# Three 128x1024 additions a step moved from GpSimd to VectorE in the front of an adaLN and mixture-of-experts kernel

## The chip, the cores and the metric

The kernel runs on one core of a Trainium2 chip. The metric is the device time of one execution, in microseconds (us); lower is better. Engines are named as in the profile: PE is TensorE's matmul side and PEld its weight loads, DVE is VectorE, ACT is ScalarE, POOL is GpSimd, SP is SyncE, whose queue (SPq) issues the regular DMAs.

## The reference

B = 16 batches of T = 512 tokens with D = 256 values, all in float32. A transformer block with six modulation vectors per batch, made from a condition vector:

```python
mod = (_silu(c) @ wmod).reshape(B, 6, 1, -1)
sa, ca, ga, sb, cb, gb = (mod[:, i] for i in range(6))
ga = (2 * (ga >= 0) - 1) * jnp.maximum(jnp.abs(ga), 0.25)      # gb likewise
h = _layernorm(x) * (1 + ca) + sa
q, k, v = split(h @ Wqkv + bqkv);  q, k = q / norm(q), k / norm(k)
x = x + ga * ((q * sum_over_tokens(k * v)) @ Wout + bout)
h = _layernorm(x) * (1 + cb) + sb
x = x + gb * (experts(h) + bias)
```

`experts` sends each token to its two best of 8 experts (softmax over `h @ router_w`, top 2), with a capacity of 1024 tokens per expert and choice; each expert is `gelu(xe @ w1) @ w2` with 1024 hidden values, weighted by the token's score.

## The kernel before, in words

The kernel has two blocks. The front, `attend_and_route`, does everything up to the routing and writes every token's row to a buffer in DRAM (`expert_in`), sorted by expert. The second block, `experts`, reads that buffer in 32 blocks of 512 tokens and does the experts' products; nothing in it is changed.

The front is a software pipeline over 16 batches. A batch is held as [128 partitions, J = 4 tokens, 256], so a tensor of a batch is 128x1024. Each engine runs a list of stages, written out by hand as pairs (stage, offset): in step n the stage works on batch n + offset (`pipeline` and `step`). The steps run from -3 to 17, an engine's own order is exactly its list, and engines wait for one another through a semaphore per product. Stage by stage, for what the change touches:

- VectorE, in the order of its list (lines 1061 to 1069): `logits_out` (L964, L970), `best` (L977), `best_no` (L983, L987), `chosen_out` (L993, a tensor_tensor of 128x8 values with both inputs in SBUF), `marks` (L1000), all for batch n-1; four kv products `kv_tile` for batch n+1 (L862, from PSUM and SBUF), between them `h_rest` (L853) for n+2 and `q_rest` (L871) for n; the rank operations for n-1 (L1023 to L1057, among them `rank_own` at L1031, with both inputs in SBUF); the token's weights (L1008 to L1016); `scaled` (L959), which writes h2c = xn2 x (1 + cb) for n-1; then `last_shifted` (L945) and `last_residual` (L952), which do something for the last batch only; the first norm's sums for n+3 (L814, L823, L838); `attended` (L907), which writes x1 for n from PSUM, rq and xg; the second norm's sums (L914, L921); `gated_weights` (L889) and so on.
- GpSimd, in the order of its list: `residual` for n-1 (L373, resid = x1 + the gated expert bias), `x_gated` for n+1 (L382, xg = x + the gated output bias), `shifted` for n-1 (token numbers L390 and L392, then L396, h2 = h2c + sb), `scatter` for n-1 (L360, eight indirect DMAs that write 128 rows each to `expert_in`). `residual` waits for x1, `x_gated` for x and the bias row to be loaded and for x1 two batches earlier, `shifted` for h2c and for the scatters two batches earlier.
- TensorE: turning xn for n+2 (L611), four kv tiles for n+1 (L623 to L628, into two PSUM buffers, so the third tile waits for the first kv product of VectorE), ranks (L708 to L713), the lengths of q (L666, one column wide), output (L679 to L681), the kv sums for n+1 (L656, one column wide), turning x1 for n (L690, which waits for `attended`), the query product for n+1 (L640 to L642), the router product for n (L698).
- SP, in `ahead(n)`: it stores resid of n-1 (L261) once `residual` is done, then loads x of n+4 (L246) and its bias row (L256) once `x_gated` has read the old ones, then the gates of n+2 (L251) once `shifted` and `residual` have read theirs. The queue is in order.

xg, resid and h2 have two buffers each (h2 a third for the last batch), x1 and h2c one, x three.

Of the kernel before, what the change touches and what calls it, by code (L numbers as in the profile page):

```python
# [9 lines left out]
ALU = mybir.AluOpType  # L10
# [3 lines left out]
P = 128  # L14
B, T, D = 16, 512, 256
J = T // P
C = D // P
E, K = 8, 2
# [12 lines left out]
GB, CB, SB, GA, GBBIAS, GABOUT = range(GATES)  # L31
# [40 lines left out]
def attend_and_route(nc, sb, ps, sem, x_rows, Wqkv, bqkv, Wout, bout, router_w, ffn_bias, cond, wmod,  # L72
# [35 lines left out]
    xt = sb("xt", [P, 3, J, D])  # L108
    gates = sb("gates", [P, 3, ROW_GATES, D])
    bout_gate = sb("bout_gate", [P, 3, D])  # L110
# [23 lines left out]
    xg = sb("xg", [P, 2, J, D])  # L134
    x1 = sb("x1", [P, J, D])
    resid = sb("resid", [P, 2, J, D])
# [6 lines left out]
    h2c = sb("h2c", [P, J, D])  # L143
    abs_gate, sign_gate = h2c[0:B, 0:2], h2c[0:B, 2:4]
    h2 = sb("h2", [P, 3, J, RW])
# [38 lines left out]
    resid_out = [sem("resid_out0"), sem("resid_out1")]  # L184
    x_in = [sem(f"x_in{t}") for t in range(3)]
    gates_in = [sem(f"gates_in{t}") for t in range(3)]
    bout_in = [sem(f"bout_in{t}") for t in range(3)]
    scattered = [sem("scattered0"), sem("scattered1")]
# [9 lines left out]
    s = {n: sem(n) for n in names}  # L198
# [3 lines left out]
    def after(engine, name, count):  # L202


        if not isinstance(count, int):
            engine.wait_ge(s[name], count)
        elif count > 0:
            engine.wait_ge(s[name], min(count, B))

    def h2_of(m, par):  # L210

        return h2[:, 2] if m == B - 1 else h2[:, par]
# [6 lines left out]
    def step(stages, n, i, par):  # L219
        for stage, off in stages:  # L220
            m = n + off
            if isinstance(m, int) and not 0 <= m < B:
                continue
            stage(m, i + (par + off) // 2, (par + off) % 2)

    def pipeline(engine, stages, *setups):


        for n in range(-3, B + 2):
            for at, setup in setups:  # L230
                if n == at:
                    setup()
            step(stages, n, n // 2, n % 2)

    with nc.Block() as block:
# [89 lines left out]
        @block.gpsimd  # L325
        def _(pool):
            pool.memset(ident[:, :], 0.0)
            pool.memset(ident_b[:, :], 0.0)
            pool.memset(before_b[:, :], 1.0).then_inc(s["ident0"], 1)
            pool.wait_ge(s["ident0"], 1)  # L330
            for m in (ident, ident_b):
                pool.affine_select(out=m[:, :], in_=m[:, :], compare_op=ALU.not_equal, fill=1.0,
                                   base=0, pattern=[[-1, P]], channel_multiplier=1)

            pool.affine_select(out=before_b[:, :], in_=before_b[:, :], compare_op=ALU.is_gt, fill=0.0,
                               base=0, pattern=[[1, P]], channel_multiplier=-1).then_inc(s["ident1"], 1)
            pool.memset(ones_b[:, :], 1.0)
            pool.memset(ones_f[:, :], 1.0)
            pool.memset(eps_col[:, :], EPS)
            pool.memset(seen[:, :], 0.0)  # L340
            pool.memset(far[:, :, :], float(2 * ROWS))
            pool.memset(choice_base[:, :, 0], 0.0)
            pool.memset(choice_base[:, :, 1], float(CAP))
            pool.iota(expert_no[:, :], pattern=[[1, E]], base=0, channel_multiplier=0,
                      allow_small_or_imprecise_dtypes=True).then_inc(s["consts0"], 1)
            pool.memset(zeros[:, :, :], 0.0).then_inc(s["zeros_ready"], 1)
            pool.wait_ge(s["zeros_ready"], 1)
            pool.memset(zeros[:, :, D + TOK].bitcast(U32), NOTOK).then_inc(s["zeros_ready"], 1)

            def scatter(m, i, par):  # L350
                if m < 2:
                    pool.wait_ge(zeros_out[m], 16 * ZSTORES // 2)
                pool.wait_ge(s["ids_ready"], m + 1)
                pool.wait_ge(s["h2_ready"], m + 1)
                pool.wait_ge(s["w1_ready"], m + 1)
                pool.wait_ge(s["row_ready"], m + 1)
                for j in range(J):
                    for k in range(K):
                        at = row[:, par, j * K + k:j * K + k + 1]
                        pool.indirect_dma_start(out=expert_in,  # L360
                                                out_offset=bass.IndirectOffsetOnAxis(ap=at, axis=0),
                                                in_=h2_of(m, par)[:, j], in_offset=None,
                                                bounds_check=ROWS - 1, oob_is_err=False
                                                ).then_inc(scattered[par], 16)

            def residual(m, i, par):

                if isinstance(m, int) and m == B - 1:
                    return
                pool.wait_ge(s["x1_ready"], m + 1)  # L370
                if not isinstance(m, int) or m > 1:
                    pool.wait_ge(resid_out[par], 16 * i)
                pool.tensor_tensor(resid[:, par], x1[:, :, :],  # L373
                                   gates[:, m % 3, GBBIAS].unsqueeze(1).broadcast_to([P, J, D]),
                                   ALU.add).then_inc(s["resid_ready"], 1)

            def x_gated(m, i, par):

                pool.wait_ge(x_in[m % 3], 16 * (m // 3 + 1))
                pool.wait_ge(bout_in[m % 3], 16 * (m // 3 + 1))  # L380
                after(pool, "x1_ready", m - 1)
                pool.tensor_tensor(xg[:, par], xt[:, m % 3],  # L382
                                   bout_gate[:, m % 3].unsqueeze(1).broadcast_to([P, J, D]),
                                   ALU.add).then_inc(s["xg_ready"], 1)

            def shifted(m, i, par):

                if 1 < m < B - 1:
                    pool.wait_ge(scattered[par], 16 * J * K * i)
                pool.iota(h2_of(m, par)[:, :, D + TOK].bitcast(U32), pattern=[[1, J]], base=T * m,  # L390
                          channel_multiplier=J)
                pool.memset(h2_of(m, par)[:, :, D + SEL].bitcast(U32), GATES * m + GB).then_inc(s["ids_ready"], 1)  # L392
                if m == B - 1:
                    return
                pool.wait_ge(s["h2c_ready"], m + 1)
                pool.tensor_tensor(h2[:, par, :, 0:D], h2c[:, :, :],  # L396
                                   gates[:, m % 3, SB].unsqueeze(1).broadcast_to([P, J, D]),
                                   ALU.add).then_inc(s["h2_ready"], 1)

            pipeline(pool, [(residual, -1), (x_gated, 1), (shifted, -1), (scatter, -1)])  # L400
            for par in (0, 1):
                pool.wait_ge(scattered[par], 16 * J * K * B // 2)

# [319 lines left out]
        def _(dve):  # L723
# [215 lines left out]
                                  router_sums[:, 1, m].unsqueeze(1).broadcast_to([P, J, E]),  # L939
                                  ALU.add).then_inc(s["rlog_ready"], 1)  # L940

            def last_shifted(m, i, par):
                if isinstance(m, int) and m == B - 1:
                    dve.wait_ge(s["h2c_ready"], B)
                    dve.tensor_tensor(h2_of(m, par)[:, :, 0:D], h2c[:, :, :],  # L945
                                      gates[:, m % 3, SB].unsqueeze(1).broadcast_to([P, J, D]),
                                      ALU.add).then_inc(s["h2_ready"], 1)

            def last_residual(m, i, par):
                if isinstance(m, int) and m == B - 1:  # L950
                    dve.wait_ge(resid_out[par], 16 * i)
                    dve.tensor_tensor(resid[:, par], x1[:, :, :],  # L952
                                      gates[:, m % 3, GBBIAS].unsqueeze(1).broadcast_to([P, J, D]),
                                      ALU.add).then_inc(s["resid_ready"], 1)

            def scaled(m, i, par):
                dve.wait_ge(s["xn2_ready"], m + 1)
# [94 lines left out]
            def rows_out(m, i, par):  # L1052
                dve.wait_ge(s["rowf_ready"], m + 1)
                if not isinstance(m, int) or m > 1:
# [7 lines left out]
                           (h_rest, 2), (kv_tile(1), 1), (q_rest(0), 0), (kv_tile(2), 1), (q_rest(1), 0),  # L1062
                           (kv_tile(3), 1), (second_rest, 1), (router_parts, 1), (router_rows, 0), (ranks_out, -1), (own_ranks, -1), (rank_sums, -1), (row_parts, -1),
                           (row_sums, -1), (rows_out, -1), (share_sums, -1), (first_weight, -1), (second_weight, -1),
                           (scaled, -1), (last_shifted, -1), (last_residual, -1),
                           (norm1_stats((0, 1, 2, 3)), 3), (norm1_mean, 3), (norm1_shift, 3),
                           (attended, 0), (norm2_stats, 0), (norm2_mean, 0), (sums_out, 1), (gated_weights, 1),
                           (norm2_shift, 0), (logit_rest, 0), (gated_rest, 1)],
# [300 lines left out]
```

## Time and profile before

| | |
|---|---|
| time, median of 3 runs | 1233.86 us (1233.73, 1233.86, 1243.32) |
| the profiled execution | 1244.97 us, span from first to last instruction 1242.9 us |
| mean granted TensorE clock | 0.941 |
| busy over the span | PE 1131.9 (91%), DVE 664.9 (53%), ACT 562.8 (45%), POOL 692.5 (56%) |
| chain that ended last | PE 61%, all other engines about 0% |
| front | to about 470 us; the experts block starts its first load at 469.98 us |
| landing of a load of x | 3.7 us (median of 16) |

All times in the rows below are from the profiled execution, and the time around its span is 2.07 us. "Busy" counts an instruction from its start to its end; consecutive starts on VectorE lie a little closer than the durations, as one starts before the last is written.

### The profile page before, as it was taken

What the parts mean: (1) busy time and instruction counts of PE and PEld (TensorE: products, weight loads), DVE (VectorE), ACT (ScalarE), POOL (GpSimd) and SP (SyncE); (2) the same over time, 40 slices, a digit from 0 to 9 for tenths busy, and PEclk for the clock granted to TensorE, in tenths of its full rate; (3) what the DMA queues carried; (4) which work ended last, traced back from release to release, by engine and by line L of the source; (5) the groups of instructions that cost most, each with busy time, mean ns of one, the idle gap of its engine ahead of it and who ended that gap; (6) DMA issues with size and microseconds to landing.
All of it is one profiled execution on the core that took longest, in us unless ns stands there. A gap on an engine that the chain in (4) does not pass through costs nothing.

```text
span 1242.9 us, 19294 instructions
## 1 busy us (share of the span) xinstructions
PE 1131.9 (91%) x7158; PEld 1009.6 (81%) x7158; DVE 664.9 (53%) x1505; ACT 562.8 (45%) x901; POOL 692.5 (56%) x675
## 2 busy tenths in 40 slices
PE   7988888888888836999999999999999999999995
PEld 5876777777777835999999999999999999999995
DVE  6677777777777753443453453444444444443332
ACT  4564554556454515444443443443443453453340
POOL 1245445557445776245755755755755755755645
PEclk9898888889888967999999999999999999999998
DMA  8963322323342225132342242242242242222212
GB/s 310 373 235 106 108 94 94 124 100 133 115 141 74 99 97 201 51 133 80 99 160 80 95 160 81 97 157 85 93 160 86 93 159 88 91 93 89 94 56 72
DMA packets 53116, 150.94 MB, mean 121 GB/s; under 512 B 11029, under 2 KB 21608, under 8 KB 50976
## 3 DMA queue, kind: packets, MB, share of 16 engines
q1 hardware_dynamic: 28448, 83.10, 19.1%
q0 software_dynamic: 24576, 66.62, 15.5%
q8 instruction: 57, 0.93, 0.3%
q14 instruction: 35, 0.29, 0.1%
HBM read 91.12 MB, written 59.34 MB: 121 GB/s over the span
## 4 chain that ended last, share of the span: by engine, by line
PE 61%; DMA 0%; DVE 0%; issue 0%; ACT 0%; POOL 0%; POOLq 0%
PE ps_y L1266 10%; PE ps_y L1268 10%; PE ps_y L1267 10%; PE ps_h L1252 10%; PE ps_h L1254 10%; PE ps_h L1253 10%; PE ps_x L1238 2%; DMA xin<-expert_in 0%; DVE xT_lo L1290 0%; ACT xT_hi L1195 0%; POOL out_dram L1165 0%; DVE y L1316 0%; DVE y L1323 0%; POOLq L1165 0%
## 5 line engine op out<-in xcount | busy, mean ns | idle before, releaser
L1305 DVE TENSOR_TENSOR g_lo<-g,g_hi 128x1024 fp32r<-128x1024 f32 x128 | 156.9, 1226 | 408.8 <-ACT g_hi L1214 408.8
L1210 ACT ACTIVATE g<-ps_h 128x1024 f32<-128x1024 f32 x128 | 131.2, 1025 | 412.7 <-PE ps_h L1254 412.7
L1266 PE MATMUL ps_y<-w_hi,g_hi 128*128 128x256 f32 x1024 | 291.6, 285 | 0.7 <-issue 0.7
L1268 PE MATMUL ps_y<-w_hi,g_lo 128*128 128x256 f32 x1024 | 288.5, 282 | 0.0
L1267 PE MATMUL ps_y<-w_lo,g_hi 128*128 128x256 f32 x1024 | 287.9, 281 | 0.0
L1165 POOL DMA_INDIRECT out_dram<-y,ids x128 | 136.7, 1068 | 207.6 <-DVE y L1323 173.8
L1252 PE MATMUL ps_h<-xT_hi,w_hi 128*128 128x512 f32 x512 | 203.1, 397 | 2.5 <-DVE xT_lo L1290 2.5
L1254 PE MATMUL ps_h<-xT_hi,w_lo 128*128 128x512 f32 x512 | 202.5, 396 | 0.0
L1253 PE MATMUL ps_h<-xT_lo,w_hi 128*128 128x512 f32 x512 | 202.1, 395 | 0.0
L1266 PEld LDWEIGHTS ps_y<-w_hi,g_hi 128*128 128x128 f32 x1024 | 192.9, 188 | 4.9 <-issue 0.8
L1267 PEld LDWEIGHTS ps_y<-w_lo,g_hi 128*128 128x128 f32 x1024 | 193.1, 189 | 4.3
L1268 PEld LDWEIGHTS ps_y<-w_hi,g_lo 128*128 128x128 f32 x1024 | 192.7, 188 | 0.0
L1158 POOL DMA_INDIRECT so_far<-out_dram,ids x128 | 148.3, 1159 | 62.8 <-issue 34.4
L1150 POOL DMA_INDIRECT gb<-gates_dram,ids x128 | 154.2, 1205 | 38.5 <-issue 33.9
L360 POOL DMA_INDIRECT expert_in<-h,row x128 | 125.7, 982 | 49.6 <-issue 38.0
L1214 ACT ACTIVATE g_hi<-g 128x1024 fp32r<-128x1024 f32 x128 | 135.8, 1061 | 4.1
L1254 PEld LDWEIGHTS ps_h<-xT_hi,w_lo 128*128 128x128 f32 x512 | 96.7, 189 | 22.7
L1252 PEld LDWEIGHTS ps_h<-xT_hi,w_hi 128*128 128x128 f32 x512 | 96.8, 189 | 19.8 <-issue 2.8
L1253 PEld LDWEIGHTS ps_h<-xT_lo,w_hi 128*128 128x128 f32 x512 | 97.1, 190 | 17.2
L396 POOL TENSOR_TENSOR h<-h2c,gates 128x1024 f32<-128x1024 f32 x15 | 35.5, 2365 | 127.5 <-DVE h2c L959 127.5
L623 PE MATMUL ps_kv<-wqkv_hi,hT_hi 128*128 128x512 f32 x128 | 60.8, 475 | 36.7 <-DVE kv L862 36.7
L1316 DVE SCALAR_TENSOR_TENSOR y<-ps_y,share,gb 128x256 f32<-128x256 f32 x128 | 61.3, 479 | 16.2 <-PE ps_y L1268 16.2
(176 smaller groups left out, 1841.8 us busy)
## 6 DMA issues: line engine op xcount, KB each, us to landing
expert_in<-zeros SPq DMA_DIRECT2D x16, 1040.0 KB, 14.3
xin<-expert_in SPq DMA_DIRECT2D x32, 520.0 KB, 3.6
w_raw<-in_L_ffn_w SPq DMA_DIRECT2D x16, 1024.0 KB, 5.8
gates<-gates_dram SPq DMA_DIRECT2D x16, 640.0 KB, 3.9
xt<-in_L_attn_x SPq DMA_DIRECT2D x16, 512.0 KB, 3.7
out_dram<-resid SPq DMA_DIRECT2D x16, 512.0 KB, 2.6
bout_gate<-gates_dram SPq DMA_DIRECT2D x16, 128.0 KB, 3.7
expert_in<-h,row POOLq DMA_INDIRECT x128, 2.5
```

Source lines behind the costliest of these rows:

```text
L1150: pool.indirect_dma_start(out=gb[:, m % 2, j], out_offset=None, in_=gates_dram, in_offset=index(m, j, SEL)).then_inc(gb_in[m % 2], 16)
L1158: pool.indirect_dma_start(out=so_far[:, m % 2, j], out_offset=None, in_=out_flat, in_offset=index(m, j, TOK), bounds_check=B * T - 1, oob_ ...
L1165: pool.indirect_dma_start(out=out_flat, out_offset=index(m, j, TOK), in_=y[:, m % 2, j], in_offset=None, bounds_check=B * T - 1, oob_is_er ...
L1210: act.activation(g[:, q % 2], ps_h[:, q % 2], ACT.Gelu_apprx_tanh).then_inc(g_ready, 1)
L1214: act.activation(g_hi[:, m % 2, 2 * q:2 * q + 2], g[:, q % 2], ACT.Copy).then_inc(ghi_ready, 1)
L1252: pe.matmul(to, w1_hi[:, w, c, fs], xT_hi[:, par, c], start=(c == 0), stop=False)
L1253: pe.matmul(to, w1_hi[:, w, c, fs], xT_lo[:, par, c], start=False, stop=False)
L1254: last = pe.matmul(to, w1_lo[:, w, c, fs], xT_hi[:, par, c], start=False, stop=(c == C - 1))
L1266: pe.matmul(to, g_hi[:, par, f, rows], w2_hi[:, w, f], start=(f == 0), stop=False)
L1267: pe.matmul(to, g_hi[:, par, f, rows], w2_lo[:, w, f], start=False, stop=False)
L1268: last = pe.matmul(to, g_lo[:, par, f, rows], w2_hi[:, w, f], start=False, stop=(f == FC - 1))
L1305: dve.tensor_tensor(g_lo[:, m % 2, 2 * q:2 * q + 2], g[:, q % 2], g_hi[:, m % 2, 2 * q:2 * q + 2].bitcast(F32), ALU.subtract).then_inc(glo ...
```

## The change

The three additions are taken from GpSimd's list and put into VectorE's, between `scaled` and the first norm's sums, for all batches; the two stages that did this for the last batch go. GpSimd's list keeps the token numbers and the scatters.

```diff
@@ gpsimd
-            def residual(m, i, par):
-                ...
-            def x_gated(m, i, par):
-                ...
-                after(pool, "x1_ready", m - 1)
-                ...
-            def shifted(m, i, par):
-
+            def labelled(m, i, par):
                 if 1 < m < B - 1:
                     pool.wait_ge(scattered[par], 16 * J * K * i)
                 pool.iota(h2_of(m, par)[:, :, D + TOK].bitcast(U32), pattern=[[1, J]], base=T * m,
                           channel_multiplier=J)
                 pool.memset(h2_of(m, par)[:, :, D + SEL].bitcast(U32), GATES * m + GB).then_inc(s["ids_ready"], 1)
-                ...
-            pipeline(pool, [(residual, -1), (x_gated, 1), (shifted, -1), (scatter, -1)])
+            pipeline(pool, [(labelled, -1), (scatter, -1)])
@@ vector
-            def last_shifted(m, i, par):
-                ...
-            def last_residual(m, i, par):
-                ...
+            def x_gated(m, i, par):
+                dve.wait_ge(x_in[m % 3], 16 * (m // 3 + 1))
+                dve.wait_ge(bout_in[m % 3], 16 * (m // 3 + 1))
+                dve.tensor_tensor(xg[:, par], xt[:, m % 3],
+                                  bout_gate[:, m % 3].unsqueeze(1).broadcast_to([P, J, D]),
+                                  ALU.add).then_inc(s["xg_ready"], 1)
+
+            def shifted(m, i, par):
+                dve.wait_ge(s["h2c_ready"], m + 1)
+                if 1 < m < B - 1:
+                    dve.wait_ge(scattered[par], 16 * J * K * i)
+                dve.tensor_tensor(h2_of(m, par)[:, :, 0:D], h2c[:, :, :],
+                                  gates[:, m % 3, SB].unsqueeze(1).broadcast_to([P, J, D]),
+                                  ALU.add).then_inc(s["h2_ready"], 1)
+
+            def residual(m, i, par):
+                dve.wait_ge(s["x1_ready"], m + 1)
+                if m > 1:
                     dve.wait_ge(resid_out[par], 16 * i)
+                dve.tensor_tensor(resid[:, par], x1[:, :, :],
+                                  gates[:, m % 3, GBBIAS].unsqueeze(1).broadcast_to([P, J, D]),
+                                  ALU.add).then_inc(s["resid_ready"], 1)
@@
-                           (scaled, -1), (last_shifted, -1), (last_residual, -1),
+                           (scaled, -1), (shifted, -1), (residual, -1), (x_gated, 1),
                            (norm1_stats((0, 1, 2, 3)), 3), (norm1_mean, 3), (norm1_shift, 3),
```

## Rows read from the trace of the kernel before

**Rows 1.** Busy time by stretch in the front; columns: us, then each engine.

```profile
core 0: us, PE busy (x) PEld busy (x) DVE busy (x) ACT busy (x) POOL busy (x), PEclk, DMA share, GB/s
200.00:240.00 40.00, 32.48 (x192) 27.52 (x190) 31.32 (x88) 21.39 (x58) 20.43 (x18) 0.87 0.30 108
```

**Rows 2.** Timeline of VectorE in one step; start, duration, what, idle before.

```profile
217.39 1.66 DVE L907 SCALAR_TENSOR_TENSOR x<-ps_qo,rq,xg 128x256 f32<-128x256 f32 x4
...
226.32 0.19 DVE L964 TENSOR_TENSOR scaled_log<-ps_s,rs 128x32 f32<-128x32 f32 x1 [2.06 <-PE ps_s L698]
...
227.96 4.83 DVE L993 TENSOR_TENSOR chosen<-top_no 128x8 f32<-128x8 uint32 x1
```

**Rows 3.** Timeline of GpSimd in the same step.

```profile
228.03 2.43 POOL L373 TENSOR_TENSOR resid<-x,gates 128x1024 f32<-128x1024 f32 x1
230.39 2.36 POOL L382 TENSOR_TENSOR xg<-xt,bout_gate 128x1024 f32<-128x1024 f32 x1
```

**Rows 4.** All instructions of line 993; duration in ns, shortest/median/longest.

```profile
L993 DVE TENSOR_TENSOR chosen<-top_no x16: 166/4820/5351, 66.5 to 449.4; 128x8 f32<-128x8 uint32 x16
```

**Rows 5.** Timeline of VectorE in the step from 269.87 us.

```profile
269.87 1.22 DVE L959 TENSOR_TENSOR h2c<-xn,gates 128x1024 f32<-128x1024 f32 x1
271.01 1.40 DVE L814 BATCH_NORM_STATS2 st<-xt 128x6 f32<-128x256 f32 x4
...
273.71 1.66 DVE L907 SCALAR_TENSOR_TENSOR x<-ps_qo,rq,xg 128x256 f32<-128x256 f32 x4
...
281.03 0.19 DVE L964 TENSOR_TENSOR scaled_log<-ps_s,rs 128x32 f32<-128x32 f32 x1 [0.45 <-PE ps_s L698]
...
291.14 1.22 DVE L959 TENSOR_TENSOR h2c<-xn,gates 128x1024 f32<-128x1024 f32 x1
```

**Rows 6.** Timeline of VectorE at the last batch.

```profile
452.39 1.22 DVE L959 TENSOR_TENSOR h2c<-xn,gates 128x1024 f32<-128x1024 f32 x1
453.65 1.22 DVE L945 TENSOR_TENSOR h<-h2c,gates 128x1024 f32<-128x1024 f32 x1
454.79 1.23 DVE L952 TENSOR_TENSOR resid<-x,gates 128x1024 f32<-128x1024 f32 x1
```

**Rows 7.** Timeline of TensorE: two waits for VectorE.

```profile
94.40 0.80 PE L623 MATMUL ps_kv<-wqkv_hi,hT_hi 128*128 128x512 f32 x1 [3.52 <-DVE kv L862]
...
275.42 1.09 PE L690 MATMUL ps_T<-ident,x 128*128 128x128 f32 x8 [1.57 <-DVE x L907]
```

**Rows 8.** Stretches behind TensorE's waits; the clock is the third column from the end.

```profile
219.14:222.56 3.42, 3.42 (x13) 3.03 (x14) 2.65 (x11) 1.74 (x4) 2.58 (x3) 0.51 0.61 222
...
233.43:236.22 2.79, 2.79 (x7) 2.21 (x8) 2.26 (x4) 0.00 (x0) 0.00 (x0) 0.50 0.68 232
94.40:99.60 5.20, 5.20 (x12) 4.18 (x13) 3.34 (x6) 1.39 (x4) 0.00 (x0) 0.50 0.42 126
260.84:266.96 6.12, 6.12 (x14) 4.51 (x14) 3.33 (x6) 1.39 (x4) 0.00 (x0) 0.50 0.33 107
```

**Rows 9.** Timeline of VectorE: attended of batches 1, 12, 13 and 15.

```profile
78.08 1.66 DVE L907 SCALAR_TENSOR_TENSOR x<-ps_qo,rq,xg 128x256 f32<-128x256 f32 x4
...
377.85 1.66 DVE L907 SCALAR_TENSOR_TENSOR x<-ps_qo,rq,xg 128x256 f32<-128x256 f32 x4
...
403.69 1.66 DVE L907 SCALAR_TENSOR_TENSOR x<-ps_qo,rq,xg 128x256 f32<-128x256 f32 x4 [1.08 <-PE ps_qo L681]
...
441.82 1.66 DVE L907 SCALAR_TENSOR_TENSOR x<-ps_qo,rq,xg 128x256 f32<-128x256 f32 x4 [1.74 <-PE ps_qo L681]
```

**Rows 10.** Timeline of TensorE in step 1.

```profile
67.98 0.50 PE L623 MATMUL ps_kv<-wqkv_hi,hT_hi 128*128 128x512 f32 x1 [0.86 <-DVE kv L862]
```

**Rows 11.** Timelines of VectorE in step 14 and of GpSimd at the end.

```profile
418.69 2.00 DVE L1031 TENSOR_TENSOR rank_own<-rank_all,onehot 128x64 f32<-128x64 f32 x1
...
456.73 0.99 POOL L360 DMA_INDIRECT expert_in<-h,row  x1 [0.78 <-POOL h L392]
```

**Rows 12.** VectorE: the longest chosen; all instructions of line 1305.

```profile
88.40 5.35 DVE L993 TENSOR_TENSOR chosen<-top_no 128x8 f32<-128x8 uint32 x1
...
L1305 DVE TENSOR_TENSOR g_lo<-g,g_hi x128: 1224/1225/1275, 485.4 to 1217.5; 128x1024 fp32r<-128x1024 f32 x128
```

More of the change, by code:

```diff
@@ L364, in scatter @@
                                                 ).then_inc(scattered[par], 16)
-            def residual(m, i, par):
[L368 to L375, printed above, removed]
-            def x_gated(m, i, par):
-                pool.wait_ge(x_in[m % 3], 16 * (m // 3 + 1))
-                pool.wait_ge(bout_in[m % 3], 16 * (m // 3 + 1))
-                after(pool, "x1_ready", m - 1)
-                pool.tensor_tensor(xg[:, par], xt[:, m % 3],
-                                   bout_gate[:, m % 3].unsqueeze(1).broadcast_to([P, J, D]),
-                                   ALU.add).then_inc(s["xg_ready"], 1)
-            def shifted(m, i, par):
+            def labelled(m, i, par):
                 if 1 < m < B - 1:
@@ L392, in shifted @@
                 pool.memset(h2_of(m, par)[:, :, D + SEL].bitcast(U32), GATES * m + GB).then_inc(s["ids_ready"], 1)
[L393 to L398, printed above, removed]
-            pipeline(pool, [(residual, -1), (x_gated, 1), (shifted, -1), (scatter, -1)])
+            pipeline(pool, [(labelled, -1), (scatter, -1)])
             for par in (0, 1):
@@ L940, in logit_rest @@
                                   ALU.add).then_inc(s["rlog_ready"], 1)
-            def last_shifted(m, i, par):
[L943 to L947, printed above, removed]
-            def last_residual(m, i, par):
-                if isinstance(m, int) and m == B - 1:
+            def x_gated(m, i, par):
[14 more added lines that the diff above has]
+                if m > 1:
                     dve.wait_ge(resid_out[par], 16 * i)
-                    dve.tensor_tensor(resid[:, par], x1[:, :, :],
-                                      gates[:, m % 3, GBBIAS].unsqueeze(1).broadcast_to([P, J, D]),
-                                      ALU.add).then_inc(s["resid_ready"], 1)
+                dve.tensor_tensor(resid[:, par], x1[:, :, :],
+                                  gates[:, m % 3, GBBIAS].unsqueeze(1).broadcast_to([P, J, D]),
+                                  ALU.add).then_inc(s["resid_ready"], 1)
             def scaled(m, i, par):
```

## The prediction

> **What bounds the kernel now.** I read the views in this order: busy time of the engines by stretch, the waits of the front, the timelines of VectorE, GpSimd and TensorE over single steps, then the granted clock of short stretches. The page's chain of work lies wholly behind 470 us, in the experts stage, where TensorE never stops and nothing is changed; what the change moves is the length of the front alone. In the front no engine is full: in 40 us TensorE is busy for 32.5, VectorE for 31.3, GpSimd for 20.4 [rows 1]. So the front is a chain with waits, repeated once a step, and a step has to be taken apart.
>
> A step goes round like this. `attended(n)` writes x1 and releases TensorE's turning of x1, then the query product, the router product, the turning of xn and four kv tiles; VectorE answers with logits, `chosen`, four kv products, the rank sums, `scaled`, the first norm's sums and the next `attended`. TensorE's third kv tile waits for the first kv product, and the turning of x1 for `attended`. In one step of the usual kind `chosen`, an operation on 128x8 values, begins at 227.96 and takes 4.83 us [rows 2]; GpSimd makes resid and xg back to back from 228.03 to 232.75 [rows 3]. It ends when they end. The median of the 16 is 4.82 and the shortest 0.17 [rows 4]. It reads two tensors from SBUF and so do GpSimd's additions; the operations on PSUM operands don't stretch beside them. In 11 of the 16 it is stretched. One step in the middle escaped, because its `chosen` came while GpSimd was still at an earlier scatter: from `scaled` at 269.87 to the next at 291.14 it took 21.27 us [rows 5], against 27.4 in its slower neighbours. That step is the pattern of what the stall costs, and the base of my sum.
>
> **Part 1: the stall goes.** With no tensor_tensor left on GpSimd, `chosen` takes 0.17 us and every step has the form of [rows 5]: 21.27 us. It also has TensorE at 2.4 GHz throughout, and this is the catch below.
>
> The Trainium skill, "SBUF — State Buffer", section "SBUF: two separate sides", has the pair of ports that VectorE and GpSimd share as a lock held for a whole instruction, given to whichever starts first, and asked for by a VectorE operation with two SBUF inputs only against a GpSimd operation that reads SBUF. The stretch agrees. The order doesn't quite: `chosen` starts 0.07 us ahead of resid and still loses. By that rule additions beside scatters wait for nothing; by the row of the longest `chosen`, below, they might, which is a rival.
>
> **Part 2: three additions come.** They stand between `scaled` and the first norm's sums. The last batch already has `scaled`, `last_shifted` and `last_residual` in a row: starts at 452.39, 453.65 and 454.79 [rows 6], so 1.26 us to the shift, which waits for `scaled` to be written, and 1.14 from there on. `scaled` alone takes 1.14 until the next start, 269.87 to 271.01 [rows 5]. New: 1.26 + 3 x 1.14 = 4.68, less 1.14, is 3.54 us a step, all of it ahead of `attended` on VectorE, which is not idle there. A step at full clock is then 21.27 + 3.54 = 24.81 us. GpSimd takes 2.42 and 2.36 us for the same work [rows 3], and that goes with nothing gained of itself: GpSimd waits anyway.
>
> **Part 3: where TensorE waits.** It loses the idle time before the third kv tile and gets 3.54 us more before the turning of x1. There it idled for 1.57 us in the escaped step [rows 7], so 5.1 us now, in every step, behind the kv sums, whose matmuls are one column wide. In the trace the clock falls to 1.2 GHz in or after such a wait: granted 0.50 or 0.51 in four stretches of 2.79, 3.42, 5.20 and 6.12 us [rows 8]. The price: `attended` to logits is 7.32 us at full clock (273.71 to 281.03) [rows 5] and 8.93 (217.39 to 226.32) [rows 2] where the stretch of 3.42 us lies in it, so 1.61, or 0.47 us for each us at the low clock. No row has a wait of 5.1 us inside the steps. Its cost is bounded by 0 (the clock holds, as in the escaped step) and 0.47 x 6.12 = 2.9. I take the 5.20 us stretch, as it follows the longest wait, 3.52 us [rows 7]: 2.44. The step is 24.81 + 2.44 = 27.25 us. So the change trades one stall for another, and the step stays where it is.
>
> The Trainium skill, "TensorE: Matmul & The Clock Gate", section "Why this matters for your kernels", advises against idle gaps between bursts of matmuls, since the clock falls in them. It speaks against this change: by it the 24.81 us step can't be had, and the sum is the one with the low clock.
>
> **Moved waits and queues.** Behind the shift on VectorE stand the residual, xg, the norm and `attended`. The shift's waits for h2c and for scatters two batches back, and xg's for x and its bias row, are long met in the middle of the front. In step -1 the gate rows must be in, and VectorE stood on them shortly after anyway: `gated_weights` needs them. SP stores resid after the residual, and loads x, the bias row and gates behind it: xg now comes some 12 us later in the step, but the x loaded then is read almost a step later. I cost this at nothing; if the cover were gone it would be the landing of x, 3.7 us (the table above). GpSimd starts scatters 1.2 us earlier and has over 10 us to spare.
>
> **The sum**, by the starts of `attended` in [rows 9].
> - Step 1: +3.54, and TensorE's wait of 0.86 us for a kv product goes [rows 10], since `wo_g` is no longer held up by GpSimd: +2.7.
> - Steps 2 to 12: 377.85 - 78.08 = 299.77 before, 11 x 27.25 = 299.75 after: 0.0.
> - Step 13 (no first norm left; 273.71 - 271.01 = 2.70 less): 27.25 - 2.70 = 24.55 against 403.69 - 377.85 = 25.84: -1.3.
> - Steps 14 and 15 (38.13 us before): +3.54, less the 1.8 us by which `rank_own` was stretched to 2.00 [rows 11]: +1.7. There TensorE hardly idled before the turnings of x1 in steps 14 and 15; now it does, by 2.4 and 4.2 us: 1.6 and 2.4 for the clock. +5.7. The additions of step 15 lie in a wait for TensorE.
> - The end: GpSimd's last scatters begin at 456.73 [rows 11] because it came late to the token numbers; h2 is written at 454.87, and with 0.8 us of preparation they begin at 455.7: -1.0.
>
> Together +6.1 us. The profiled execution took 1244.97 us, span 1242.9. The median of the three runs shown is 1233.86; one of them took 1243.32. I hold that the 9.5 to 11 us between them are in the front: an escaped step saves about 6.1 us (27.4 - 21.3), the profiled execution has one, and two more give 12. Which step escapes hangs on a few tenths of a us. The changed kernel has no such steps, so it doesn't get the 1234 us runs back: 1243.3 + 6.1 = **1249.4 us**, 1.3% over the median. About 1% (12.3 us: 1221.5 to 1246.2) is what a measurement here can tell from no change.
>
> **Rivals.**
> - A, faster: the clock holds. TensorE stays at 2.4 GHz over the 5.1 us. For it: the escaped step kept it over 1.57 us. Against: all waits of about 3 us cost it. Place: the turning of x1; it decides from where that matmul burst runs at full clock. Then 11 x 2.44 and 4.0 fall away: 6.1 - 30.8 = -24.7, 1218.6 us.
> - B: the low stretch is short, as the one of 2.79 us [rows 8], 1.3 us a step: 11 x 1.14 + 1.4 = 13.9 less, 1235.5 us.
> - C, slower: scatters hold up the additions. The longest `chosen`, 5.35 us, began at 88.40 [rows 12], 0.6 us before resid, with only a scatter running. If one addition a step waits 0.6 us: 14 x 0.6 = 8.4, 1257.8 us; if two wait a whole scatter of 0.99 us [rows 11], 14 x 1.98 = 27.7, 1277 us. Against: g_lo, of the same size and with two SBUF inputs, never took more than 1.275 us in 128 times beside gathers and scatters [rows 12].
> - D: `chosen` is stretched by the scatters and not by the additions, so the change doesn't do what it says: a step of 27.4 + 3.5 = 30.9, 11 x 3.65 = 40 over the forecast, 1290 us.
> - E: the 9.5 us between the runs of before have a cause that both kernels share: 1233.86 + 6.1 = 1240.0 us.
>
> **Chances.** Forecast 0.47, E 0.20, B 0.12, C 0.10, A 0.08, D 0.03. Faster by over 1% is A: 0.08. Within 1% are E, B and 0.07 of the forecast: 0.39. Slower is the rest: 0.53. The range 1233 to 1257 leaves out A, D, half of C and a little of B.
>
> **What would show it.** Right: every `chosen` at 0.17 us; three VectorE additions of 1.22 us; scaled to scaled near 27.2 us with no wait before the third kv tile and about 5 us before the turning of x1; a granted clock near 0.5 for 5 us behind it. Wrong: steps near 24.8 (A) or 26.1 (B); additions over 1.3 us (C); a long `chosen` (D); a front as long as predicted, but a median near 1240 (E).

## The result, and the profile after

| | before | after |
|---|---|---|
| median | 1235.96 us (1233.73 to 1243.32, 4 runs) | 1251.58 us (1248.36 to 1253.83, 4 runs) |
| profiled execution | 1244.97 us, span 1242.9 | 1253.05 us, span 1251.1 |
| mean granted TensorE clock | 0.941 | 0.922 |

The ratio is 1.0114, interval 1.0062 to 1.0166: the changed kernel is about 1% slower. The forecast was 1249.4 us. The profiled executions differ by 8.1 us, where the sum had 6.1.

The timeline of VectorE over one step of the changed kernel (start, duration, what, idle before it):

```profile
236.50 1.22 DVE L941 TENSOR_TENSOR h2c<-xn,gates 128x1024 f32<-128x1024 f32 x1
237.76 1.22 DVE L926 TENSOR_TENSOR h<-h2c,gates 128x1024 f32<-128x1024 f32 x1
238.90 1.22 DVE L934 TENSOR_TENSOR resid<-x,gates 128x1024 f32<-128x1024 f32 x1
240.04 1.22 DVE L918 TENSOR_TENSOR xg<-xt,bout_gate 128x1024 f32<-128x1024 f32 x1
241.17 1.40 DVE L787 BATCH_NORM_STATS2 st<-xt 128x6 f32<-128x256 f32 x4
...
243.87 1.66 DVE L880 SCALAR_TENSOR_TENSOR x<-ps_qo,rq,xg 128x256 f32<-128x256 f32 x4
...
253.69 0.19 DVE L946 TENSOR_TENSOR scaled_log<-ps_s,rs 128x32 f32<-128x32 f32 x1 [2.88 <-PE ps_s L671]
...
255.34 0.17 DVE L975 TENSOR_TENSOR chosen<-top_no 128x8 f32<-128x8 uint32 x1
```

From `scaled` to the norm's sums it is 241.17 - 236.50 = 4.67 us, where [rows 5] have 1.14; 4.68 was forecast. `chosen` takes 0.17 us where [rows 2] have 4.83, and so do all 16, against the median of 4820 ns in [rows 4]:

```profile
L975 DVE TENSOR_TENSOR chosen<-top_no x16: 166/168/173, 64.6 to 458.7; 128x8 f32<-128x8 uint32 x16
```

What has been won there stands in TensorE's waits. Over 60 to 430 us its waits for x1 are 13 of 5.2 us at the longest, 64.0 us together. Two lines of the waits after (total, times, longest), then the timeline of TensorE and GpSimd in the step shown, and the granted clock of its parts:

```profile
PE ps_T L663 <- DVE x L880: 64.0, 13, 5.2
DVE scaled_log L946 <- PE ps_s L671: 37.3, 14, 2.9
```

```profile
245.58 1.97 PE L663 MATMUL ps_T<-ident,x 128*128 128x128 f32 x8 [5.10 <-DVE x L880]
247.20 0.78 PE L613 MATMUL ps_qo<-hT_hi,wqkv_hi 128*128 128x512 f32 x1
247.78 0.63 PE L614 MATMUL ps_qo<-hT_lo,wqkv_hi 128*128 128x512 f32 x1
...
251.34 0.40 PE L614 MATMUL ps_qo<-hT_lo,wqkv_hi 128*128 128x512 f32 x1
```

```profile
239.81 1.18 POOL L360 DMA_INDIRECT expert_in<-h,row  x1 [16.78 <-DVE h L926]
241.29 0.97 POOL L360 DMA_INDIRECT expert_in<-h,row  x1 [0.30 <-issue]
```

```profile
core 0: us, PE busy (x) PEld busy (x) DVE busy (x) ACT busy (x) POOL busy (x), PEclk, DMA share, GB/s
...
245.58:251.00 5.42, 5.42 (x17) 4.64 (x18) 3.84 (x15) 2.21 (x5) 3.84 (x6) 0.50 0.83 309
251.00:253.70 2.70, 2.70 (x22) 2.53 (x22) 0.01 (x1) 1.69 (x3) 0.00 (x0) 1.00 0.01 5
```

Behind the wait of 5.10 us (1.57 in [rows 7]) the turning of x1 takes 1.97 us, not 1.09, and one matmul of the query product 0.63 us, not 0.40: TensorE is at 1.2 GHz for 5.4 us and then back at 2.4. From `attended` to the logits it is 253.69 - 243.87 = 9.82 us, against 7.32 in [rows 5]. So the low clock costs 2.50 us a step; 2.44 was forecast. The steps measure 27.1 to 27.3 us, and `attended` goes from 80.46 (batch 1) to 380.36 (batch 12), 299.90 us against the 299.77 of [rows 9]: one stall for another, to 0.1 us.

The 8 us come at the ends of the front: step 1 has 24.83 us against 22.43, and steps 14 and 15 have 44.48 against 38.13. After those the experts block's first turning starts at 482.46 us where the kernel before has 474.15, 8.3 us later; the spans differ by 8.2.

### The profile page after: what moved, and what is told of

Read it like the earlier page. It is cut to its first block, busy times and chain, and to the rows that moved or that the text cites. A ratio compares the mean times of both kernels' runs of the same rounds, so it can differ in the third digit from the quotient of the medians.

```text
span 1251.1 us, 19308 instructions
## 1 busy us (share of the span) xinstructions
PE 1129.5 (90%) x7158; PEld 1013.1 (81%) x7158; DVE 659.1 (53%) x1551; ACT 562.8 (45%) x901; POOL 590.0 (47%) x629
## 3 DMA queue, kind: packets, MB, share of 16 engines
q0 software_dynamic: 24576, 66.62, 15.5%
## 4 chain that ended last, share of the span: by engine, by line
PE 60%; DMA 0%; DVE 0%; issue 0%; ACT 0%; POOL 0%; POOLq 0%
PE ps_y L1248 10%; PE ps_y L1250 10%; PE ps_y L1249 10%; PE ps_h L1234 10%; PE ps_h L1236 10%; PE ps_h L1235 10%; PE ps_x L1220 2%; DMA xin<-expert_in 0%; DVE xT_lo L1272 0%; ACT xT_hi L1177 0%; POOL out_dram L1147 0%; DVE y L1298 0%; DVE y L1305 0%; POOLq L1147 0%
## 5 line engine op out<-in xcount | busy, mean ns | idle before, releaser
L360 POOL DMA_INDIRECT expert_in<-h,row x128 | 130.2, 1017 | 335.8 <-DVE h L926 229.3
L663 PE MATMUL ps_T<-ident,x 128*128 128x128 f32 x128 | 29.8, 409 | 68.3 <-DVE x L880 68.2
L663 PEld LDWEIGHTS ps_T<-ident,x 128*128 128x128 f32 x128 | 23.7, 213 | 69.8 <-DVE x L880 69.8
```

## The experiments

The theory: with the stall on `chosen` gone a step costs 21.3 us plus 3.5 for the additions plus 2.5 for a clock that falls in TensorE's longer wait. The rivals: the wait alone costs it and the clock nothing; GpSimd's operations, whoever does the additions, hold VectorE up; the runs of before differ by something that both kernels share. In the runs that fill a wait, TensorE makes matmuls that nobody reads, into a buffer that the turning of x1 then overwrites.

**1. The wait filled.**

```diff
+            def fill(m, i, par):
+                after(pe, "hhi_ready", m + 3)
+                after(pe, "hlo_ready", m + 3)
+                for _ in range(18):
+                    pe.matmul(ps_T[:, 0], wqkv_hi[:, 0, 0:P], wqkv_hi[:, 0, 0:512], start=True, stop=True)
...
-                          (x1_turn, 0),
+                          (fill, 0), (x1_turn, 0),
```

> The changed kernel with 18 more matmuls of 512 columns a step, whose results nobody reads, ahead of TensorE's turning of x1: about 3.9 us of work in the 5.1 us wait. Theory (the low clock behind that wait costs 2.5 us a step): the turning of x1 and the query product run at 2.4 GHz, a step takes 24.8 instead of 27.3 us, 11 x 2.5 and about 3 us at the end fall away, 1221 us. Rival (VectorE's own chain sets 27.3 us, the clock is only a companion): steps stay at 27.3 us, 1251 us.

Measured 1226.63 us (1222.54 to 1227.75), ratio to before 0.9872 (0.982 to 0.9924). The timeline of TensorE:

```profile
253.76 4.35 PE L696 MATMUL ps_T<-wqkv_hi 128*128 128x512 f32 x18
259.00 1.09 PE L663 MATMUL ps_T<-ident,x 128*128 128x128 f32 x8 [0.89 <-DVE x L887]
```

TensorE does 18 matmuls more a step and the kernel is 25 us faster than the changed one. The steps from batch 1 to batch 12 take 24.8 us each, the forecast's step at full clock (24.81), and the turning of x1 takes 1.09 or 1.10 us wherever all its eight records are there, in 11 of 12. That settles the clock's part: 27.3 - 24.8 = 2.5 us a step. Nothing else of the step was touched, and the wait for VectorE itself stays. The time is still 5.6 us over the 1221 that I expected. Step 1 takes 28.7 us here and 24.8 in the changed kernel, most likely because TensorE has no wait before the turning of batch 0, so that the 18 matmuls (4.36 us at 56.49) stand in its way there.

**2. The additions narrow.** In batches 2 to 14 each of the three additions covers only 8 of the 256 values (in batch 15 the residual and the gated input too), so this kernel leaves out most of the gated input, the residual and the shift.

```diff
-                dve.tensor_tensor(xg[:, par], xt[:, m % 3],
+                w = D if m < 2 else 8
+                dve.tensor_tensor(xg[:, par, :, 0:w], xt[:, m % 3, :, 0:w],
```

> The changed kernel with the three additions made on 8 of 256 values per token for batches 2 to 14 (the rest of their values is left out), waits and order unchanged. Theory (the three additions stand in VectorE's chain at full price): each is worth about 1.0 us of the step, so a step falls to 21.7 us where the clock holds and 23.3 where it doesn't, 12 x 4 to 5.6 us: 1184 to 1203 us. Rival (the additions are mostly hidden, the waits and the order cost): over 1235 us.

Measured 1198.62 us (1195.96 to 1200.4), ratio 0.9661 (0.9613 to 0.9709). From batch 3 to batch 12 the steps are 21.7 to 24.1 us: 21.7 or 22.0 where the clock held, 24.1 where it fell, 23.2 or 23.3 where it fell late. TensorE waits 2.00 us for x1 instead of 5.10, so the additions are worth 3.1 us there, all on the path. The mean step falls by 4.0 us, (299.90 - 256.22) / 11: the additions themselves, and about 1 us of the clock's price which the shorter wait gives back.

Two successive waits of the same length, on TensorE's timeline:

```profile
241.96 1.62 PE L663 MATMUL ps_T<-ident,x 128*128 128x128 f32 x8 [2.00 <-DVE x L880]
...
265.23 1.09 PE L663 MATMUL ps_T<-ident,x 128*128 128x128 f32 x8 [2.00 <-DVE x L880]
```

In the first the clock falls while the turning runs, in the second only behind it.

**3. The stall taken out of the kernel before by one wait.** The additions stay on GpSimd; `residual` waits until the one-hot marks are written, and so can't meet `chosen`.

```diff
                 pool.wait_ge(s["x1_ready"], m + 1)
+                pool.wait_ge(s["onehot_ready"], m + 1)
```

> The kernel before with one wait more: GpSimd's resid and xg start only when VectorE has written the one-hot marks, just behind chosen. All additions stay on GpSimd. Theory (chosen is stretched by GpSimd's additions alone): chosen takes 0.17 us in all steps, a step takes 21.3 us at full clock and up to 22.9 with a low stretch, against 27.4 in 10 stalled steps: 45 to 60 us less, 1176 to 1191 us. Rival (scatters stretch it too, or the additions only move the stall to rank_own): steps over 26 us, not below 1225 us.

Measured 1202.95 us (1195.71 to 1204.19), ratio 0.9676 (0.9618 to 0.9734): the stall goes without any addition on VectorE. `chosen` takes 0.17 us in all 16. VectorE, GpSimd and TensorE, from their timelines:

```profile
252.73 0.17 DVE L994 TENSOR_TENSOR chosen<-top_no 128x8 f32<-128x8 uint32 x1
```

```profile
253.30 2.43 POOL L374 TENSOR_TENSOR resid<-x,gates 128x1024 f32<-128x1024 f32 x1 [1.73 <-issue]
```

```profile
242.66 1.97 PE L691 MATMUL ps_T<-ident,x 128*128 128x128 f32 x8 [1.57 <-DVE x L908]
```

The theory's mechanism holds, its step doesn't: 22.8 us twice and then 23.8 to 24.1 instead of the 21.3 of the escaped step, so the time is 12 us over the top of what I expected. The wait for x1 is the 1.57 us of [rows 7], but where the turning there took 1.09 us it takes 1.97 here, and the granted clock of 242.60 to 248.40 is 0.51. The clock falls behind a wait of 1.57 us too. The kernel before had shown that: the second wait of [rows 7] is its one exception, and this is TensorE's row in the step of [rows 2]:

```profile
219.10 1.91 PE L690 MATMUL ps_T<-ident,x 128*128 128x128 f32 x8 [1.57 <-DVE x L907]
```

From batch 1 to batch 12 the wait for x1 is 1.57 to 1.81 us there in every step. Over the 7 us from the start of the turning the mean granted clock is 0.76 to 0.79 in 11 of the 12, and 1.00 only in the escaped step. So it is not the wait of 5.1 us that first makes the clock fall: it falls in run 3 without a single addition on VectorE.

**4. The same with the wait filled.** Run 3, with 7 unread matmuls added as in run 1 (`range(7)`).

> The kernel of e3_before_wait with 7 more matmuls of 512 columns a step ahead of the turning of x1, whose results nobody reads: 1.6 us of work in the 1.57 us wait. Theory (its steps of 23.9 us are the 21.3 us of the escaped step and 2.5 us of low clock): steps of 21.3 to 21.6 us at 2.4 GHz, 11 x 2.4 less, 1173 to 1180 us. Rival (something else holds its steps at 23.9 us): 1203 us.

Measured 1175.71 us (1174.6 to 1176.18), ratio 0.9465 (0.9397 to 0.9533), the best kernel of this study. The steps are 21.3 us, those of [rows 5] (two of 21.5 and 21.6), and TensorE, the unread matmuls counted, is busy for 40.00 of 40.00 us where [rows 1] have 32.48:

```profile
200.00:240.00 40.00, 40.00 (x272) 35.55 (x272) 31.06 (x128) 27.30 (x69) 27.72 (x26) 1.00 0.39 135
```

So the base of my sum, 21.27 us, is what a step costs without the stall and at full clock, and the low clock cost run 3 23.9 - 21.3 = 2.6 us a step.

**5. Two additions late.** The changed kernel with the residual and the gated input at the end of VectorE's step, behind `attended`; the shift stays.

```diff
-                           (scaled, -1), (shifted, -1), (residual, -1), (x_gated, 1),
+                           (scaled, -1), (shifted, -1),
...
-                           (norm2_shift, 0), (logit_rest, 0), (gated_rest, 1)],
+                           (norm2_shift, 0), (logit_rest, 0), (gated_rest, 1), (residual, 0), (x_gated, 1)],
```

> The changed kernel with the residual and xg additions at the end of VectorE's step, where it waits 2.9 us for the router product, and the shift alone left ahead of attended. Theory: attended comes 2.28 us earlier and TensorE's wait shrinks to 2.8 us; the additions hide while the clock is low and cost 1.8 us where it is high, so a step takes 24.4 to 25.0 us, 12 x 2.3 to 2.9: 1217 to 1224 us. Rival (what matters is VectorE's busy time, not the place): 1250 us.

Measured 1207.08 us (1205.01 to 1210.52), ratio 0.9734 (0.9684 to 0.9783). Steps are 23.9 to 24.1 us where I expected 24.4 to 25.0, and the time is 10 us under the range. The wait for x1 is 2.83 us, which is 5.10 less 2 x 1.14, and the clock still falls:

```profile
245.46 1.97 PE L663 MATMUL ps_T<-ident,x 128*128 128x128 f32 x8 [2.83 <-DVE x L880]
```

```profile
251.75 1.22 DVE L918 TENSOR_TENSOR xg<-xt,bout_gate 128x1024 f32<-128x1024 f32 x1
252.88 0.18 DVE L946 TENSOR_TENSOR scaled_log<-ps_s,rs 128x32 f32<-128x32 f32 x1
```

The additions now stand where VectorE waited 2.88 us for the router product. It comes to the logits without a wait.

**6. And the wait filled** (12 unread matmuls).

> The kernel of e4_late with 12 such matmuls a step (2.8 us). Theory (its late additions are hidden only while TensorE runs slowly): at full clock VectorE has 0.45 us to spare ahead of the logits instead of 2.9, so the additions cost 1.8 us, a step takes 24.3 us against 23.9, and the time stays within 1205 to 1212 us. Rival (the late additions are free in any case): steps of 22.5 us, 1191 us.

Measured 1195.53 us (1195.31 to 1198.12), ratio 0.9634 (0.9564 to 0.9704). That is outside what the theory gave and nearer to the rival. The step is 22.9 us, not 24.3; my estimate charged the two late additions to the path, and at full clock only 22.9 - 21.3 - 1.26 = 0.3 us of them shows. VectorE, after the logits:

```profile
247.44 0.18 DVE L953 TENSOR_TENSOR scaled_log<-ps_s,rs 128x32 f32<-128x32 f32 x1
...
253.89 0.42 DVE L842 TENSOR_TENSOR kv<-ps_kv,k_sb 128x256 f32<-128x256 f32 x1 [0.56 <-ACT k_sb L449]
```

The last kv product still waits for ScalarE's k, so there is slack behind the logits that takes a delay up. The same edit without the filling has 23.9 to 24.1 us, so the low clock costs only 1.0 to 1.3 us here.

**7. Before, unchanged, for a second profile.**

> The kernel before, unchanged, for a second profile. Theory (the 10 us between its runs are escaped steps): a time under 1240 us goes with two or more steps near 21 us in which chosen takes 0.17 us, one near 1244 us with one or none. Rival (the runs differ outside the steps, by something that both kernels share): the steps add up to the same 386 us from attended of batch 0 to attended of batch 15, whatever the time.

Measured 1241.92 us (1237.36 to 1243.53, 8 runs), beside 1241.5 us of the same kernel in 19 further runs (18 of them from 1232.79 to 1248.69, one at 1254.0). The profiled execution took 1237.36 us, 7.6 less than the first one. From `attended` of batch 0 to that of batch 15 it has 434.07 - 55.59 = 378.48 us against 441.82 - 55.65 = 386.17, so all 7.6 to 7.7 us are in the front, and they are one escaped step more, of batch 1 to 2. VectorE in it:

```profile
86.97 0.17 DVE L993 TENSOR_TENSOR chosen<-top_no 128x8 f32<-128x8 uint32 x1
```

and GpSimd:

```profile
86.73 0.97 POOL L360 DMA_INDIRECT expert_in<-h,row  x1 [0.30 <-issue]
88.01 0.98 POOL L360 DMA_INDIRECT expert_in<-h,row  x1 [0.30 <-issue]
88.99 2.46 POOL L373 TENSOR_TENSOR resid<-x,gates 128x1024 f32<-128x1024 f32 x1
```

In the first profile the same `chosen` came 1.4 us later, beside the last scatter of the batch, and took 5.35 us [rows 12]. GpSimd's rows there are 88.03 for the last scatter and 89.02 for resid. So `chosen` got through beside a scatter with another scatter behind it, and not beside the last one, with the addition next. The whole first profile agrees: 11 `chosen` began beside the last scatter of a batch, 0.37 to 0.93 us after its start, and all 11 were held; 4 began beside an earlier one, 0.17 to 0.81 us after its start, and took 0.17 us. This escaped step is worth 7.6 us (106.91 - 78.08 = 28.83 in the first profile, 99.28 - 78.01 = 21.27 here), not 6.1.

What brings `chosen` forward by 1.4 us is the clock. The turning of x1 ahead of it, at 79.72 us, takes 1.10 us here and 1.97 in the first profile, and the granted clock of 79.70 to 85.30 is 1.00, where 79.79 to 86.00 in the first profile have 0.77. The other escaped step, [rows 5], has 1.00 too. So an escaped step lacks two things at once, the stall and the low clock. The runs of before near 1233 us have no profile, so that they have more such steps is not shown.

**8. The shift alone on VectorE**, the kernel before otherwise.

```diff
-                pool.tensor_tensor(h2[:, par, :, 0:D], h2c[:, :, :],
-                                   gates[:, m % 3, SB].unsqueeze(1).broadcast_to([P, J, D]),
-                                   ALU.add).then_inc(s["h2_ready"], 1)
...
             def last_shifted(m, i, par):
-                if isinstance(m, int) and m == B - 1:
-                    dve.wait_ge(s["h2c_ready"], B)
-                    dve.tensor_tensor(...)
+                dve.wait_ge(s["h2c_ready"], m + 1)
+                if 1 < m < B - 1:
+                    dve.wait_ge(scattered[par], 16 * J * K * i)
+                dve.tensor_tensor(...)
```

> The kernel before with the shift alone moved to VectorE; resid and xg stay on GpSimd, where they start about 1 us earlier as the scatters do. Theory (chosen waits for GpSimd's additions to end): chosen stays stretched in all steps, to 2.5 to 4 us, ends at about 18.3 us behind scaled instead of 19.2, and steps take 25 to 26.5 us: 1216 to 1236 us. Rival (each addition on VectorE costs its 1.2 us wherever the step is bound): 12 x 1.26 more than before, 1254 us.

Measured 1248.57 us (1243.16 to 1251.13, 10 runs), ratio 1.0071 (1.0045 to 1.0096). Neither the time nor the mechanism that I expected: `chosen` takes 0.17 us in 15 of 16, and the steps are 26.3 to 28.1 us all the same. The stall has only changed its victim. VectorE, then GpSimd, then all instructions that read or write the logits:

```profile
252.85 0.19 DVE L959 TENSOR_TENSOR scaled_log<-ps_s,rs 128x32 f32<-128x32 f32 x1 [3.16 <-PE ps_s L692]
253.08 2.62 DVE L965 TENSOR_TENSOR logits<-scaled_log,rest_log 128x32 f32<-128x32 f32 x1
255.73 0.37 DVE L972 MAX8 top<-logits 128x8 f32<-128x8 f32 x4
```

```profile
250.92 2.37 POOL L373 TENSOR_TENSOR resid<-x,gates 128x1024 f32<-128x1024 f32 x1
253.23 2.40 POOL L382 TENSOR_TENSOR xg<-xt,bout_gate 128x1024 f32<-128x1024 f32 x1
```

```profile
L965 DVE TENSOR_TENSOR logits<-scaled_log,rest_log x16: 191/2810/4275, 65.2 to 453.2; 128x32 f32<-128x32 f32 x16
```

The scatters start earlier, because the shift no longer runs on GpSimd, and so do resid and xg behind them. Now the two meet `logits`, a VectorE addition of two SBUF tensors like `chosen`. It starts at 253.08 and ends at 255.70, when xg ends at 255.63; `scaled_log`, with one operand in PSUM, took its 0.19 us while resid ran. The Trainium skill, "SBUF — State Buffer", section "SBUF: two separate sides", has the shared ports as a lock held for a whole instruction and given to whichever starts first; the trace agrees on who can be blocked. But `logits` stays blocked over the change from resid to xg, and `chosen` was held in [rows 2] and [rows 12] though it had started first, with the addition next on GpSimd.

**9. The shift on VectorE and the wait of run 3.**

To the edit of run 8 comes, in `residual`:

```diff
+                pool.wait_ge(s["onehot_ready"], m + 1)
```

> The kernel before with the shift alone on VectorE (as in the run shift only) and, besides, GpSimd's residual held back until onehot is written. In the shift-only run the stall was found on logits, the addition of two SBUF tensors just ahead of the top-8 search: about 2.9 us in place of 0.2, with GpSimd's resid and xg beside it. If that is where the time of the shift-only run went, logits and chosen are both at about 0.2 us here and a step falls by 2.7 to the shift-only run (26.3 to 28.1), to 23.7 to 25.4; 12 such steps make 30 to 35 us, so 1212 to 1222 us. If the long wait for logits' input is the greater part (TensorE at its low clock behind a wait of about 3 us, which this edit leaves) and the stall on logits was covered by it, steps stay over 26 and the time over 1235 us.

Measured 1210.95 us (1208.24 to 1211.84), ratio 0.9764 (0.9724 to 0.9803), a little under what was expected. `logits` and `chosen` are short, the steps 23.8 to 24.2 us save one of 25.3:

```profile
L966 DVE TENSOR_TENSOR logits<-scaled_log,rest_log x16: 191/192/216, 64.7 to 413.8; 128x32 f32<-128x32 f32 x16
```

So the 38 us between runs 8 and 9 were the stall, on another operation. TensorE's wait for x1, 3.12 us at 225.19 us, with the turning at 1.97 us, is left.

**10. The changed kernel once more.**

> The changed kernel once more, unchanged, for a second profile. I forecast that it has no escaped steps, so its steps are equal and its time is nearly one number; yet its four runs lay between 1248.4 and 1253.8 us. If the spread comes from the front (a turning of x1 now and then at full clock, or a missed transfer), attended(0) to attended(15) differs between the two profiles by as much as the spans do. If it comes from the experts block or from the start, the front is within 0.5 us of the first profile's and the difference lies there. Time expected 1248 to 1254 us, ratio to before 1.005 to 1.015.

Measured 1251.95 us (1249.9 to 1253.4), ratio 1.0101 (1.006 to 1.0142), with a span of 1249.7 us, 1.4 less than in the first profile. `attended` of batch 0, in the first profile and in this one:

```profile
55.63 1.66 DVE L880 SCALAR_TENSOR_TENSOR x<-ps_qo,rq,xg 128x256 f32<-128x256 f32 x4 [0.53 <-PE ps_qo L654]
```

```profile
54.68 1.66 DVE L880 SCALAR_TENSOR_TENSOR x<-ps_qo,rq,xg 128x256 f32<-128x256 f32 x4 [0.54 <-PE ps_qo L654]
```

Of the 1.4 us, 0.95 are there before the first `attended` and 0.5 in the front behind it, 393.85 us to batch 15 against 393.33. The steps are the same to 0.1 us from the third one (batch 2 to 3) on, and none escapes. The start makes a part of the spread; the other executions, which reach 1248.4 and 1253.8, were not profiled, so the rest stays open.

## Why the prediction was right, and where it missed

**The stall goes.** Right: 16 of 16 at 0.17 us. But what it hangs on was told too simply. It is not `chosen` that stalls but whichever VectorE operation on two SBUF tensors meets GpSimd's additions (run 8), and one wait on GpSimd takes it away as well (runs 3 and 9). And it is not true that without the stall every step has the form of [rows 5], with TensorE at 2.4 GHz: run 3 has no stall and steps of 23.9 us. The 21.27 us are a step without the stall and without the low clock.

**Three additions.** Right: 4.67 us from `scaled` to the norm's sums where 4.68 was forecast, each 1.22 us long, and all 3.5 us come out on the path: 24.8 us in run 1 against 21.3 in run 4.

**Where TensorE waits, and the clock.** Right in place and size: a wait of 5.10 us, 5.42 us at 0.50 behind it, 2.50 us from `attended` to the logits, 2.5 in run 1's steps. Not borne out in the cause: I put the low clock down to the wait that the additions lengthen. It costs 2.6 us a step (run 3 against run 4) with the wait of 1.57 us too. The sum holds all the same, because its base of 21.27 us had no low clock in it, and that is luck: I took the one step out of 12 in which the clock had stayed up for the usual form. The Trainium skill, "TensorE: Matmul & The Clock Gate", section "Why this matters for your kernels", advises against idle gaps between bursts of matmuls. The runs bear it out: filling the gap gave 2.5 us a step back in run 1 and 2.6 in run 4.

**Moved waits.** Right: the shift, the residual and xg follow one another without idle time. `attended` of batch 0 starts at 55.63 us where it started at 55.65, so the gate rows hold nothing up in the first steps either.

**The sum, term by term** (profiled executions; forecast, then measured):

| term | forecast | measured |
|---|---|---|
| step 1 | +2.7 | +2.4 |
| steps 2 to 12 | 0.0 | +0.1 |
| step 13 | -1.3 | -1.2 |
| steps 14 and 15 | +5.7 | +6.35 |
| the end, to the experts block's first turning | -1.0 | +0.65 |

The last two are the terms that were mis-sized. At the end I counted that GpSimd would begin its last scatters 1.0 us sooner after `attended`; they begin 465.01 - 449.48 = 15.5 us after it, against 456.73 - 441.82 = 14.9 before. The last router product is why. Its row after:

```profile
453.42 3.58 PE L671 MATMUL ps_s<-router_cb,wmod_sb 128*128 128x8 f32 x16 [1.11 <-ACT wmod_sb L483]
```

Before, the same product took 1.95 us behind the same wait of 1.11. I had priced the low clock up to the turning of x1 in step 15 and not in what stands behind it: that turning, at 451.20 us after a wait of 1.83, still runs at 1.10 us. My wait of 4.2 us for it didn't come, and I had read the rows of before wrongly, where TensorE idles 1.82 us at this place already. `attended` itself waits 2.49 us for the output product there (1.74 in [rows 9]), which comes late from the 13 us with a mean clock of 0.61 before it:

```profile
436.00:449.00 13.00, 10.84 (x68) 10.66 (x68) 8.39 (x33) 4.87 (x11) 2.58 (x5) 0.61 0.15 58
```

Without the 1.63 us of the router product the end would have been -1.0.

**The time.** The forecast had 1249.4 us for a kernel measured at 1251.58 and 1251.95. The sum was 2.0 us short against the profiled execution. It was laid on 1243.3, which is 1.7 us under the profiled execution of before.

**The rivals.** A (the clock holds) and B (the low stretch is short) fall by the 5.42 us at 0.50 and by run 1. C (scatters hold up the additions) falls by the additions' 1.22 us throughout; its reason, the `chosen` beside a scatter, is explained by run 7: resid stood behind that scatter. D falls by `chosen`. E (the runs of before differ by something that both kernels share) falls by run 7, which finds the whole difference between two profiles of before in one escaped step, and by the medians of runs 7 and 10 of the two kernels, 1241.9 and 1252.0 us. That the changed kernel "has no such steps" is right; that it would therefore hold to one number is not, since its runs spread over 5.5 us.

**What I left out.** Run 3 takes the stall away and leaves everything else: 27.4 to 23.9 us, 3.5 us a step, for a wait of 1.7 us on GpSimd. The other 2.6 of the 6.1 us that I gave the stall are the low clock, which run 3 and the changed kernel both keep. So the change gains about 3.5 us a step and pays 3.4 for the additions (23.9 to 27.3). That the two are about equal was enough for the forecast.

## What to carry to other kernels

A stall between two engines that share ports belongs to the meeting, not to the operation: before moving work, make the one engine wait for the other's short operation, and look which of its neighbours is hit next. When a wait of TensorE appears in the sum, price it twice, once as time and once as the clock of the matmuls behind it, and read the clock in many steps before one of them is taken as the base: here the step with the clock up was the exception. Where such work must be added, put it where that engine itself waits, here behind `attended`, in front of the logits.

## What the runs showed of the hardware that I had not expected

- Waits of 1.57 to 1.81 us on TensorE, behind sums one column wide, were followed by a low clock in 11 of 12 steps of the kernel before (0.76 to 0.79 over 7 us) and by 1.00 in one. In run 2 the granted clock stayed at 1.00 over the 7 us behind one wait of 2.00 us (220.27) and fell during the turning behind another (241.96). The wait's length alone doesn't tell. What does wasn't tried.
- More matmuls made the kernel faster: 18 unread ones a step give 1226.6 us against 1251.6, and 7 give 1175.7 against 1203.0.
- `chosen`, 0.17 us long, was let through 0.24 us after a scatter had started with another behind it, and was held for 5.35 us when it came 0.37 us after the start of the last scatter (88.03), ahead of resid.
- In most steps of the changed kernel two of a batch's eight scatter instructions take 1.17 to 1.18 us and the others 0.97 or 0.98: the first, beside the additions (239.81), and the seventh (247.68), which starts 0.16 us after VectorE's `wo_g`. VectorE's additions beside them don't stretch: 1.215 to 1.246 us in all 48.
